# Single routed slots: weights stationary, 128 tokens moving, no transposes of h

**Profile.** One profiled execution on the slowest core, in us unless ns is written; L12 is line 12 of the kernel. 1 busy time (PEld: TensorE's weight loads), 2 busy tenths in 40 slices (PEclk: granted clock), 3 DMA queues, 4 the chain that ended last, 5 costly groups with the idle time before them and its releaser, 6 DMA issues.

```text
span 656.2 us, 15449 instructions
## 1 busy us (share of the span) xinstructions
PE 577.4 (88%) x5212; PEld 406.2 (62%) x5212; DVE 415.5 (63%) x926; ACT 343.8 (52%) x572; POOL 396.4 (60%) x335
## 2 busy tenths in 40 slices
PE   3698777998779989897979999999999999999990
PEld 1243335776656555454546787888787787878860
DVE  5997985999868645999854454544445454445440
ACT  3987777988789845653444333343333333333420
POOL 5689999999852044232355536657566756667442
PEclk9898886999899999998999999999999999999996
DMA  8447301263347799853576546667556666657522
GB/s 257 108 70 172 65 1 26 50 141 48 50 101 216 181 240 260 216 130 102 137 124 108 90 81 99 100 91 109 88 98 105 95 105 90 108 89 106 92 33 33
DMA packets 121102, 72.44 MB, mean 110 GB/s; under 512 B 91779, under 2 KB 114246, under 8 KB 121030
## 3 DMA queue, kind: packets, MB, share of 16 engines
q1 hardware_dynamic: 101974, 44.01, 30.2%
q0 software_dynamic: 19056, 27.43, 26.0%
HBM read 29.47 MB, written 22.15 MB: 79 GB/s over the span
## 4 chain that ended last, share of the span: by engine, by line
PE 51%; DVE 18%; POOL 7%; ACT 7%; issue 5%; SPq 5%; DMA 5%; POOLq 0%; ACTq 0%; DVEq 0%
PE bank L1556 50%; DVE bank L1146 4%; SPq L555 3%; DMA out<-w_stage,map_i 3%; DVE hidden L1446 2%; DVE bank L1454 2%; PE bank L1923 1%; POOL arena L745 1%; POOL qx L656 1%; ACT arena L840 1%; POOL arena L663 1%; POOL arena L649 1%; POOL w_sh L681 1%; DVE arena L1193 1%; ACT arena L945 1%
## 5 line engine op out<-in xcount | busy, mean ns | idle before, releaser
L1556 PE MATMUL bank<-qx,arena 128*128 128x256 f16 (+1 forms) x1584 | 154.0, 276 | 3.5 <-ACT hidden L920 1.9
L769 POOL DMA_INDIRECT out<-w_stage,map_i x71 | 113.8, 1604 | 69.6 <-DMA out<-w_stage,map_i 35.9
L1556 PE MATMUL bank<-arena 128*128 128x34 f16 (+5 forms) x1282 | 118.1, 235 | 28.4 <-DMA arena<-in_bk 7.4
L1556 PEld LDWEIGHTS bank<-qx,arena 128*128 (+1 forms) x1584 | 124.9, 98 | 22.3 <-issue 7.9
L1525 DVE TENSOR_TENSOR hidden<-bank,hidden 128x512 f32<-128x512 f32 x71 | 49.1, 692 | 107.1 <-ACT hidden L1043 105.3
L1556 PEld LDWEIGHTS bank<-arena 128*128 128x128 f16 (+1 forms) x1282 | 73.7, 102 | 62.1 <-issue 25.6
L756 POOL DMA_INDIRECT qx<-rows_d,map_i x71 | 74.5, 1050 | 58.7 <-DVE lane_w L1517 36.4
L1043 ACT ACTIVATE hidden<-bank 128x512 f32<-128x512 f32 x71 | 42.4, 598 | 124.6 <-PE bank L1556 124.6
L1556 PE MATMUL bank<-arena,w_stage 128*128 x852 | 104.7, 273 | 1.3 <-ACT w_stage L1049 1.2
L1556 PE MATMUL bank<-qx,w_sh 128*128 128x512 f16 x384 | 90.2, 382 | 5.0 <-DVE hidden L1446 2.9
L1556 PEld LDWEIGHTS bank<-arena,w_stage 128*128 128x128 f16 x852 | 81.7, 98 | 18.8 <-issue 4.7
(11 more groups left out here) (193 smaller groups left out, 702.5 us busy)
## 6 DMA issues: line engine op xcount, KB each, us to landing
w_stage<-in_w_all SPq DMA_DIRECT2D x27, 512.0 KB, 3.8
out<-x_sb POOLq DMA_DIRECT2D x16, 512.0 KB, 7.0
x_sb<-in_x SPq DMA_DIRECT2D x8, 512.0 KB, 7.5
rows_d<-arena SPq DMA_DIRECT2D x8, 512.0 KB, 3.8
qx<-rows_d,map_i POOLq DMA_INDIRECT x71, 2.9
qx<-qx SPq DMA_TRANSPOSE x71, 3.2
out<-w_stage,map_i POOLq DMA_INDIRECT x71, 3.9
arena<-arena SPq DMA_TRANSPOSE x56, 2.5
```

The lines of the kernel that those rows point to most:

```text
L769: pool.indirect_dma_start(out=out, out_offset=bass.IndirectOffsetOnAxis(ap=map_i[:, 1, i:i + 1], axis=0), in_=y_sb[:, r], in_offset=None, ...
L1556: return pe.matmul(o, a, b, start=first, stop=last, skip_group_check=not check)
```

**Old kernel.**

| what | before |
|---|---|
| time, median of 3 runs | 656.54 us (655.48 to 657.88) |
| the profiled execution's own time | 657.94 us |
| its span | 656.2 us |
| TensorE matmul busy | 577.4 us (88%) |
| VectorE busy | 415.5 us (63%) |
| ScalarE busy | 343.8 us (52%) |
| GpSimd busy | 396.4 us (60%) |

**Task.**

```python
xf = _layernorm(x).reshape(T, D)                     # T = 4096, D = 256, H = 512, E = 8
shared = _swiglu(xf, sh_gate, sh_up, sh_down)
router_probs = softmax(xf @ gate_w.T)
w, idx = top_k(router_probs, 2); w = w / sum(w)
comb = zeros((T, E)).at[arange(T)[:, None], idx].add(w)
g = silu(einsum('td,ehd->teh', xf, eg))
u = einsum('td,ehd->teh', xf, eu)
eo = einsum('teh,edh->ted', g * u, ed)
out = x + shared + einsum('ted,te->td', eo, comb)
```

**Change tried.** For a single slot, the gate and up products take blocks of 128 x 128 weights as the stationary side and the slot's 128 tokens as the moving side, four blocks for each of gate and up. `h` then has the hidden channels on the partitions, and the down products take it from `h_sp` as it is. The transposes, `ht`, ScalarE's copies and their semaphores are gone, and the down products write one of four banks (4 to 7) in place of three.

```diff
-        ht = stage_w[:, 3072:4096].bitcast(F16).rearrange(...)
...
         # ScalarE, slot_step
-                if k >= 1 and not is_big(k - 1):
-                    m = rank_of[steps[k - 1][0]]
-                    act.wait_ge(sp_used, k)
-                    if m >= 2:
-                        act.wait_ge(sp_down, m - 1)
-                    act.copy(ht[:, m % 2], bank[4][:, :].bitcast(F16).rearrange(
-                        "p (s f t) -> p s f t", s=2, f=FC)).then_inc(sp_ht_copied, 1)
...
         # VectorE, slot_step
-                    if big[n]:
-                        dve.wait_ge(sp_used, k - 1)
-                    else:
-                        dve.wait_ge(sp_down, rank_of[n] + 1)
+                    dve.wait_ge(sp_used, k - 1)
...
-                        ins = dve.tensor_scalar(y_sb[:, a], bank[5 + n % 3][:, bass.ts(t, C)],
+                        ins = dve.tensor_scalar(y_sb[:, a], bank[4 + n % 4][:, bass.ts(t, C)],
...
             def up_small(k, e):
                 r = buffers(steps[k][0])[0]
                 for m in range(2):
-                    for i, (a, c) in enumerate(THREE):
-                        for hf in range(HF):
-                            ins = mm(bank[2 * m + k % 2][:, :], xgt[:, r, c * HF + hf],
-                                     w_rt[:, bass.ds(e, 1), m, a, bass.ts(hf, F)].squeeze(1),
-                                     i == 0 and hf == 0, i == 2 and hf == HF - 1)
+                    for f in range(FC):
+                        for i, (a, c) in enumerate(THREE):
+                            for hf in range(HF):
+                                ins = mm(bank[2 * m + k % 2][:, bass.ts(f, P)],
+                                         w_rt[:, bass.ds(e, 1), m, a, hf * F + f * P:hf * F + f * P + P].squeeze(1),
+                                         xgt[:, r, c * HF + hf], f == 0 and i == 0 and hf == 0,
+                                         i == 2 and hf == HF - 1)
                 ins.then_inc(sp_up, 1)
...
             def down_small(k, e):
                 n = steps[k][0]
-                m = rank_of[n]
-                pe.wait_ge(sp_ht_copied, m + 1)
-                for i, (a, c) in enumerate(THREE):
-                    for f in range(FC):
-                        ins = mm(bank[5 + n % 3][:, 0:C], ht[:, m % 2, c, f],
+                pe.wait_ge(sp_hl, k + 1)
+                for f in range(FC):
+                    for i, (a, c) in enumerate(THREE):
+                        ins = mm(bank[4 + n % 4][:, 0:C], h_sp[:, k % 3, c, bass.ts(f, P)],
                                  w_rt[:, bass.ds(e, 1), 2, a, bass.ts(f, C)].squeeze(1),
-                                 i == 0 and f == 0, i == 2 and f == FC - 1)
-                ins.then_inc(sp_down, 1)
-
-            def transpose_h(k):
-                m = rank_of[steps[k][0]]
-                pe.wait_ge(sp_hl, k + 1)
-                if m >= 1:
-                    pe.wait_ge(sp_ht_copied, m)
-                for sp_ in range(2):
-                    for f in range(FC):
-                        c = (sp_ * FC + f) * 64
-                        ins = pe.transpose(bank[4][:, c:c + 64].bitcast(F16),
-                                           h_sp[:, k % 3, sp_, bass.ts(f, P)], ident[:, :])
                 ins.then_inc(sp_used, 1)
...
             # TensorE, slot_step
-                    if st == 0 and n >= 3:
-                        pe.wait_ge(sp_y, n - 2)
+                    if st == 0 and n >= 4:
+                        pe.wait_ge(sp_y, n - 3)
                     (down_big if big[n] else down_small)(k - 2, expert_of(n))
-                if 1 <= k <= NK and not is_big(k - 1):
-                    transpose_h(k - 1)
```

More of the change, by code:

```diff
@@ L108, in build @@
         h_sp = stage_w[:, NBUF * C:NBUF * C + 3 * F].bitcast(F16).rearrange("p (r s n) -> p r s n", r=3, s=2)
-        ht = stage_w[:, 3072:4096].bitcast(F16).rearrange("p (r s f t) -> p r s f t", r=2, s=2, f=FC)
         rows_d = nc.dram_tensor("rows_d", (T, RW), F32, kind="Internal").ap()
@@ L352, in build @@
         sp_used = sem("sp_used")
-        sp_ht_copied = sem("sp_ht_copied")
-        sp_down = sem("sp_down")
         sp_y = sem("sp_y")
@@ L436, in same_kind @@
             return next(o for o in range(NSL) if big[o] == big[n] and rank_of[o] == rank_of[n] - back)
-        def is_big(k):
-            return big[steps[k][0]]
         GATE_STEP = (4, 4, 6, 7, 8, 9, 10, 12)
@@ L1055, in slot_step @@
                     act.copy(h_sp[:, k % 3, 0], h_f[:, k % 2]).then_inc(sp_hh, 1)
-            for k in range(NK + 1):
+            for k in range(NK):
                 slot_step(k)
@@ L1898, in down_big @@
                         for i, (a, c) in enumerate(THREE):
-                            ins = mm(bank[5 + n % 3][:, bass.ts(t, C)], h_sp[:, k % 3, c, f * 2 * P + t * P:f * 2 * P + t * P + P],
+                            ins = mm(bank[4 + n % 4][:, bass.ts(t, C)], h_sp[:, k % 3, c, f * 2 * P + t * P:f * 2 * P + t * P + P],
                                      w_rt[:, bass.ds(e, 1), 2, a, bass.ts(2 * st + f, C)].squeeze(1),
@@ L1905, in down_small @@
                 n = steps[k][0]
-                m = rank_of[n]
-                pe.wait_ge(sp_ht_copied, m + 1)
-                for i, (a, c) in enumerate(THREE):
-                    for f in range(FC):
-                        ins = mm(bank[5 + n % 3][:, 0:C], ht[:, m % 2, c, f],
-                                 w_rt[:, bass.ds(e, 1), 2, a, bass.ts(f, C)].squeeze(1),
-                                 i == 0 and f == 0, i == 2 and f == FC - 1)
-                ins.then_inc(sp_down, 1)
-            def transpose_h(k):
-                m = rank_of[steps[k][0]]
-                pe.wait_ge(sp_hl, k + 1)
-                if m >= 1:
-                    pe.wait_ge(sp_ht_copied, m)
-                for sp_ in range(2):
-                    for f in range(FC):
-                        c = (sp_ * FC + f) * 64
-                        ins = pe.transpose(bank[4][:, c:c + 64].bitcast(F16),
-                                           h_sp[:, k % 3, sp_, bass.ts(f, P)], ident[:, :])
+                pe.wait_ge(sp_hl, k + 1)
+                for f in range(FC):
+                    for i, (a, c) in enumerate(THREE):
+                        ins = mm(bank[4 + n % 4][:, 0:C], h_sp[:, k % 3, c, bass.ts(f, P)],
+                                 w_rt[:, bass.ds(e, 1), 2, a, bass.ts(f, C)].squeeze(1),
+                                 f == 0 and i == 0, f == FC - 1 and i == 2)
                 ins.then_inc(sp_used, 1)
```

**Estimate beforehand.** TensorE's own work in the routed stage was taken to bound the kernel: 0.45 us of transposes saved, 0.08 us added, about 0.36 us net per single slot, 19 x 0.36 = 6.8 us, giving 649.7 us, range 645.5 to 656.0.

**After the run.** Slower: a run takes 8.0% more time than it did.

The changed kernel takes 708.79 us (median of 4 runs, 707.73 to 712.77) against 656.83 us before: a ratio of 1.080, 95% interval 1.076 to 1.085. It is slower by 52 us, which is the other side of the forecast.

The account below looks back on a forecast made before the run.

Parts of the forecast that it names:

- TensorE sets the pace in the routed stage.: Routed stage, 372 to 622 us: TensorE waited 0.7 us in all, so its own work per slot counts.
- The transposes cost 0.45 us per single slot, and 19 of 21 slots lie ahead of the scatters that end the kernel.: Single slots: removing eight transposes saves 0.45 us each; the tail of scatters moves with 19 of 21, net 6.8 us.
- At that pace 48 take 2.67 us, 0.08 us more than now.: Single slot's gate and up products: 48 matmuls of 128 columns at the transposes' 56 ns apiece, against 2.59 us before.
- The pairs stay as they are.: Pair steps: unstated assumption; the forecast counted a gain for single slots alone, about 0.36 us each.
- The scatters keep up.: Closing scatters: a pair's took 6.63 us, leaving the single 5.2 of the 11.8 us TensorE would need for both.
- The strongest way to the other side: Single slots' 48 register-addressed matmuls pay 109 ns each: up products 5.2 us, about 698 us in all; slower given 0.14.

**Why the forecast missed.**

The main cause: TensorE's queue has to compute a weight address in a register for 32 of a single slot's 48 short matmuls, and it can't do that in the 56 ns that the array takes for each, so the array waits for instructions. With the same 48 loads and matmuls at fixed addresses the kernel took 659.65 us in place of 708.79. The 52 us of loss are a gain and a larger loss: with the transposes and their copies merely removed, and the old gate and up products kept, the kernel took 648.08 us, 8.5 us less than before; the new gate and up products cost 60.7 us on top of that. Fixing the single slots' addresses gives back 49 of the 60.7.

- *TensorE sets the pace in the routed stage.* Right, before and after. But the forecast took pace to mean the array's work. After the change it is the queue in front of the array, seen as 17.7 us of gaps released by `issue` and, more, as matmuls that stand 89 ns apart without a gap that the trace counts. TensorE's busy share hardly shows it: 87% after, 88% before.
- *The transposes cost 0.45 us per single slot, and 19 of 21 slots lie ahead of the scatters that end the kernel.* The cost is right: 19 x 0.45 is 8.6 us, and removing them alone gave 8.5 us. The count isn't tested by this, as the interval of 6.4 to 11.6 us allows all 21. The forecast also let the closing chain of scatters start at 612.48 us; in the trace before, the one at 623.93 us had still idled 3.23 us for VectorE's scaling of a down product (start, us, engine, line, operation, idle before), and 20 of the 21 groups of transposes lie ahead of it:

```profile
623.93 1.68 POOL L769 DMA_INDIRECT out<-w_stage,map_i  x1 [3.23 <-DVE w_stage L1539]
```

- *"At that pace 48 take 2.67 us, 0.08 us more than now."* This is the step that failed: the forecast priced the 48 short matmuls at the transposes' 56 ns each. The array keeps that pace: with fixed addresses the 48 took 2.68 us and the single step 3.99 us against 3.90. In the changed kernel they took 4.28 us with 0.56 us of gap behind them, so the term put at 0.08 us measured 2.25 us (4.84 against 2.59). The transposes were a model for the array alone; their operands stand at fixed addresses, so they said nothing of the address computations.
- *The pairs stay as they are.* This was assumed without being said, and it failed too. In the changed kernel a pair step took 4.32 us on average. With fixed addresses in the single slots alone it was 4.21 us, against 4.03 with the transposes merely removed, and the kernel took 11.6 us more: an estimate from these means puts some 9 us of it on the 50 pair steps, and 21 x 0.09 us, 1.9 us, on the short matmuls themselves. With the pairs' gate and up addresses fixed as well, every pair step stood at 3.93 us and the kernel took 644.08 us, so a pair step is itself close to what the queue can feed. The trace of the kernel before had the sign: the second steps of its pairs, which hold no transposes, took 3.92 to 4.48 us for the same matmuls. That the old single slot, with 12 long matmuls and 8 computations in 2.6 us of gate and up products, let the queue run ahead, and that 48 short ones don't, is inferred from these step times; no run shows how full the queue is. How the loss splits between singles and pairs may depend on which is fixed first; the pairs alone weren't. The two loads of the expert number per step weren't taken away by themselves.
- *The scatters keep up.* Right: with the transposes removed the end moved by about as much as TensorE gained, and in the changed kernel the gathers waited 72 us for lane weights, against 28 us before.
- *The strongest way to the other side* said that matmuls whose weights are addressed through a register would not hold 56 ns but pay the 109 ns of the pairs' matmuls. It was given 0.14 and 698 us. It looked in the right place, but its price came near by luck. A register address by itself costs nothing measurable: with one address in a register for all 48 they took 2.68 or 2.69 us in 15 of 17 single slots, and the kernel took 661.71 us. And 109 ns is the array's time for 256 columns, as the pairs' 24 matmuls took 2.62 us at fixed addresses too. Measured were 89 ns, the gap behind the 48, and slower pair steps that it had left out: 708.79 us in all.

The Trainium skill, TensorE: Matmul & The Clock Gate, section Back-to-back issue gap, states about 81 ns per matmul for a sustained stream of loads and matmuls at 128 columns. Here the trace doesn't agree: 48 with a load each ran at 56 ns when their addresses were fixed, and the measurement decides. The same section's gap for a single matmul, N / 2.4 + 2.5 ns at the full clock, gives an estimate of 55.8 ns for 128 columns, and with this the trace agrees. The changed kernel's 89 ns lies so near the 81 that it could be taken for the array's limit; only the run with fixed addresses told them apart.

**What to carry to other kernels.**

Where an operand's address depends on a value known at run time, count the address computations between the matmuls, and price the queue beside the array: cutting the same columns into four times as many matmuls kept the array's time within 0.09 us per slot but, with 32 address computations per slot in place of 8, cost 2.3 us per slot (49 us over 21) of waiting for instructions. A model for the pace of short matmuls must have the same kind of addresses. Idle time released by `issue` on an engine that sets the pace, and the same operation further apart than elsewhere in the trace, are the two signs to look for.

**What the runs showed of the hardware.**

Matmuls of 128 columns, each with its own weight load, stand 56 ns apart in a run of 48 (2.68 us) as in a run of 8 (0.45 us), at a granted clock of 1.00 in the stage. One address in a register for all 48 costs them nothing measurable: 2.68 or 2.69 us in 15 of 17 single slots, as at fixed addresses. With 16 computed addresses among the 48 they take 3.08 us on average (one run), with 32 it is 4.88 us, each from the first start to the start of the down products. The cost is far from linear: 16 computations per slot cost the kernel 6 us (one run), 32 cost 49 us. That the first ones pass while the array is busy would explain it, but isn't shown.
